# Pooling sums of x by accumulating DMAs from a permuted layout of x, in a non-local block with pyramid pooling

**Profile.** The page is one execution under the profiler, slowest core; times in us unless marked ns, Lnnn a source line. Parts: engine busy times, 40 slices in busy tenths (PEclk is TensorE's granted clock), DMA queues, the critical chain, the costliest instruction groups (busy, mean ns, idle before and its releaser), DMA issues. The chain is left out here.

```text
span 298.8 us, 3395 instructions; the slowest of 8 cores (292.6 to 298.8 us)
## 1 busy us (share of the span) xinstructions
PE 276.8 (93%) x1016; PEld 185.2 (62%) x1016; DVE 266.0 (89%) x507; ACT 201.7 (68%) x330; POOL 99.7 (33%) x99
## 2 busy tenths in 40 slices
PE   7979797989989989999899979999999897999993
PEld 7757485747755667567555658666765575555551
DVE  0556859998999999999999998999999999999952
ACT  1338779569659647995498926896589438970674
POOL 1039991605033262332653171364524300000000
PEclk9999979999999999999999997999999999999998
DMA  5599000000005600055002730026300000151255
GB/s 151 163 281 319 18 2 0 2 1 0 0 2 202 234 4 1 0 192 217 32 0 82 251 110 0 1 112 219 111 0 0 2 0 0 55 213 66 110 219 219
DMA packets 10354, 26.83 MB, mean 90 GB/s; under 512 B 1504, under 2 KB 2144, under 8 KB 10336
## 3 DMA queue, kind: packets, MB, share of 16 engines
q1 hardware_dynamic: 9216, 26.22, 25.1%
q10 hardware_dynamic: 1120, 0.40, 0.6%
HBM read 13.51 MB, written 13.11 MB: 89 GB/s over the span
## 5 line engine op out<-in xcount | busy, mean ns | idle before, releaser
L520 PE MATMUL banks<-probs,gT_scaled 100*128 100x400 f32 (+1 forms) x256 | 91.5, 501 | 1.1 <-DVE probs L1387 1.0
L1015 ACT ACTIVATE probs<-banks,neg_max 125x800 f32<-125x800 f32 x64 | 58.8, 922 | 36.1 <-DVE neg_max L1312 34.0
L520 PEld LDWEIGHTS banks<-probs,gT_scaled 100*128 100x128 f32 (+1 forms) x256 | 47.8, 189 | 35.9 <-issue 4.0
L1387 DVE SCALAR_TENSOR_TENSOR probs<-pair_probs,ratio,probs 100x800 f32<-100x800 f32 x64 | 68.0, 1087 | 0.0
L512 PE MATMUL banks<-theta_hi,phi_hi 128*125 128x400 f32 x128 | 54.1, 422 | 8.7 <-DVE y_sb L1396 3.8
L535 PE MATMUL banks<-y_sb,Ww_scaled 128*128 128x400 f32 x128 | 46.3, 503 | 2.0 <-ACT theta L1002 1.0
L475 PE MATMUL banks<-x_ring,tw_sb 128*128 128x400 f32 x128 | 45.8, 502 | 1.6 <-ACT probs L1015 1.0
L513 PE MATMUL banks<-theta_lo,phi_hi 128*125 128x400 f32 x128 | 44.7, 349 | 0.0
L514 PE MATMUL banks<-theta_hi,phi_lo 128*125 128x400 f32 x128 | 44.7, 349 | 0.0
L382 POOL TENSOR_TENSOR theta_lo<-theta,theta_hi 128x800 fp32r<-128x800 f32 x14 | 28.9, 2066 | 47.2 <-ACT theta_hi L1007 47.1
L343 POOL TENSOR_TENSOR pair_sums<-x_ring 128x800 f32<-128x800 f32 x14 | 26.1, 1872 | 38.2 <-DMA x_ring<-in_x 38.2
(11 more groups left out here) (69 smaller groups left out, 301.7 us busy)
## 6 DMA issues: line engine op xcount, KB each, us to landing
x_ring<-in_x SPq DMA_DIRECT2D x32, 400.0 KB, 4.8
out<-x_ring SPq DMA_DIRECT2D x32, 400.0 KB, 2.5
tw_sb<-in_theta_wT ACTq DMA_DIRECT2D x1, 128.0 KB, 6.3
gw_sb<-in_g_wT ACTq DMA_DIRECT2D x1, 128.0 KB, 7.8
Ww_sb<-in_W_wT ACTq DMA_DIRECT2D x1, 128.0 KB, 8.2
tb_sb<-in_theta_b ACTq DMA_DIRECT2D x1, 0.5 KB, 8.8
gb_sb<-in_g_b ACTq DMA_DIRECT2D x1, 0.5 KB, 9.2
bn<-in_bn_params ACTq DMA_DIRECT2D x1, 5.0 KB, 7.8
```

Source lines behind the costliest of these rows:

```text
L520: nc.tensor.matmul(banks[:, Y_AT[b][c], 0:CW], gT_scaled[0:rows(t), b % 2, t * P:(t + 1) * P], probs[0:rows(t), b % 2, t, chunk(c)], start ...
L1015: nc.scalar.activation(pairs_of(probs[0:WL, b % 2, t, half(h)]), score_ps(b, t, h)[0:WL], ACT.Exp, bias=neg_max[0:WL, b % 2, t:t + 1], acc ...
L1387: nc.vector.scalar_tensor_tensor(out=probs[0:WK, b % 2, t, half(h)], in0=pair_probs[0:WK, b % 2, t // 2, half(h)], scalar=ratio[0:WK, b % ...
```

**Old kernel.**

| | before |
|---|---|
| time, median of 3 | 300.38 us (300.08 to 300.78) |
| span of the profiled execution, slowest core | 298.8 us |
| spans of the 8 cores | 292.6 to 298.8 us |
| PE busy | 276.8 us (93%) |
| DVE busy | 266.0 us (89%) |
| ACT busy | 201.7 us (68%) |
| POOL busy | 99.7 us (33%) |
| DMA, mean | 90 GB/s, 26.83 MB |
| chain that ended last | PE 25%; DVE 13%; issue 4%; ACT 1% |

**Task.**

```python
def psp(feats):                       # feats [n, c, t, v] = [64, 128, 64, 25]
    f = feats.reshape(n * v, c, t)
    outs = []
    for s in (1, 4, 8, 16):
        p = f.reshape(n * v, c, s, t // s).mean(axis=-1)
        outs.append(p.reshape(n, c, s * v))
    return jnp.concatenate(outs, axis=-1)

g_x = psp(conv1x1(x, g_w, g_b))       # x [64, 256, 64, 25]
phi = g_x
g_perm = jnp.swapaxes(g_x, 1, 2)
theta = jnp.swapaxes(conv1x1(x, theta_w, theta_b).reshape(B, C2, T * V), 1, 2)
f = softmax(einsum('bnc,bcs->bns', theta, phi), axis=-2)
y = softmax(einsum('bns,bsc->bnc', f, g_perm), axis=-2)
y = jnp.swapaxes(y, 1, 2).reshape(B, C2, T, V)
z = conv1x1(y, W_w, W_b) + x
z = (z - bn_mean) * (rsqrt(bn_var + eps) * bn_gamma) + bn_beta   # per channel
return relu(z)
```

**Modification.** The host lays the positions of images 1 to 7 of each core out so that the four members of a pooling window stand 400 apart: the 1600 positions are four parts of 400, and the sum of the parts is the array of pooling sums. Image 0 stays as it was; the host puts the output back in order. In the kernel, SyncE loads part 0 of an image into `quad_sums` (two buffers now), and GpSimd issues three transfers that add parts 1 to 3 from DRAM to it, each one waiting for the one before. The sums on GpSimd and `pair_sums` go. The loads and stores of x stay.

```diff
--- before.py
+++ after.py
@@ -55,8 +55,7 @@
 
         x_ring = sb("x_ring", [P, XBATCHES * CH, N])
 
-        pair_sums = sb("pair_sums", [P, CH, N // 2])
-        quad_sums = sb("quad_sums", [P, CH, FINE])
+        quad_sums = sb("quad_sums", [P, 2, CH, FINE])
         phi = sb("phi", [P, PHI])
         fold = sb("fold", [P, 2 * WK + WK + 2 * V + V])
         level_1_scale = sb("level_1_scale", [P, V])
@@ -169,8 +168,8 @@
         bn_step = sem("bn_step")
         consts_ready = sem("consts_ready")
         first_quads_ready = sems("first_quads_ready", 2)
-        pairs_ready = sems("pairs_ready", CH)
-        quads_ready = sem("quads_ready")
+        quad_landed = sems("quad_landed", 2)
+        quad_added = sems("quad_added", 2)
         g_ready = sem("g_ready")
         phi_fine_ready = sem("phi_fine_ready")
         fold_step = sem("fold_step")
@@ -255,6 +254,12 @@
             return after
 
         LANDED = 2 * 16
+        QUAD_ADDED = (WINDOW - 1) * 16
+
+        def quad_turn(b):
+
+            return (b - 1) // 2
+
         FINE_COLS, LEVEL_1_COLS = slice(0, FINE), slice(FINE, PHI)
         QUAD = 2
 
@@ -269,6 +274,10 @@
                 for pair in range(2):
                     sp.dma_start(x_half(b, h)[:, half(pair)], x_dram[b, :, h, half(pair)]
                                  ).then_inc(x_landed[b % XBATCHES][h], 16)
+
+            def load_quad_part(b):
+                after(g_ready, b - 1)
+                sp.dma_start(quad_sums[:, b % 2], x_dram[b, :, :, 0:FINE]).then_inc(quad_landed[b % 2], 16)
 
             def store(b, k):
                 h, pair = k // 2, k % 2
@@ -281,32 +290,39 @@
                                  ).then_inc(first_landed[h][pair], 16)
             for h in range(CH):
                 sp.wait_ge(first_landed[h][1], 16)
+            load_quad_part(1)
             load_x(1, 1)
             load_x(1, 0)
+            load_quad_part(2)
             load_x(2, 0)
             load_x(2, 1)
+            load_quad_part(3)
             load_x(3, 1)
             load_x(3, 0)
             store(0, 3)
             store(0, 2)
+            load_quad_part(4)
             load_x(4, 1)
             store(0, 1)
             store(0, 0)
             load_x(4, 0)
             store(1, 3)
             store(1, 2)
+            load_quad_part(5)
             load_x(5, 1)
             store(1, 0)
             store(1, 1)
             load_x(5, 0)
             store(2, 0)
             store(2, 1)
+            load_quad_part(6)
             load_x(6, 0)
             store(2, 3)
             store(2, 2)
             load_x(6, 1)
             store(3, 3)
             store(3, 2)
+            load_quad_part(7)
             load_x(7, 1)
             store(3, 0)
             store(3, 1)
@@ -336,19 +352,13 @@
             fold_a, fold_b = fold[:, 0:2 * WK], fold[:, 2 * WK:3 * WK]
             fold_c, fold_d = fold[:, 3 * WK:3 * WK + 2 * V], fold[:, 3 * WK + 2 * V:]
 
-            def pair_half(b, h):
-                after(x_landed[b % XBATCHES][h], LANDED * landings(b))
-                after(quads_ready, b - 1)
-                src = x_half(b, h)
-                nc.gpsimd.tensor_tensor(pair_sums[:, h, :], src[:, 0::2], src[:, 1::2], ALU.add
-                                        ).then_inc(pairs_ready[h], 1)
-
-            def quads(b):
-                after(g_ready, b)
-                for h in range(CH):
-                    after(pairs_ready[h], b)
-                nc.gpsimd.tensor_tensor(quad_sums[:], pair_sums[:, :, 0::2], pair_sums[:, :, 1::2],
-                                        ALU.add).then_inc(quads_ready, 1)
+            def add_quad_part(b, k):
+                if k == 1:
+                    after(quad_landed[b % 2], 16 * (quad_turn(b) + 1))
+                else:
+                    after(quad_added[b % 2], QUAD_ADDED * quad_turn(b) + 16 * (k - 1))
+                nc.gpsimd.dma_start(quad_sums[:, b % 2], x_dram[b, :, :, k * FINE:(k + 1) * FINE],
+                                    accum_op=ALU.add).then_inc(quad_added[b % 2], 16)
 
             def level_1_phi(b):
                 after(phi_fine_ready, b + 1)
@@ -394,59 +404,59 @@
             nc.gpsimd.affine_select(out=ident[:], in_=ident[:], compare_op=ALU.not_equal, fill=1.0, base=0,
                                     pattern=[[-1, P]], channel_multiplier=1).then_inc(ident_made, 1)
             level_1_phi(0)
-            pair_half(1, 0)
-            pair_half(1, 1)
-            quads(1)
+            add_quad_part(1, 1)
+            add_quad_part(2, 1)
             save_level_1_lo(0)
+            add_quad_part(1, 2)
             bn_power()
-            pair_half(2, 0)
+            add_quad_part(2, 2)
+            add_quad_part(1, 3)
+            add_quad_part(2, 3)
             save_theta_lo(1, 1)
-            pair_half(2, 1)
-            quads(2)
             level_1_phi(1)
+            add_quad_part(3, 1)
             save_phi_lo(1)
             save_theta_lo(1, 0)
-            pair_half(3, 0)
-            pair_half(3, 1)
-            quads(3)
+            add_quad_part(3, 2)
             save_level_1_lo(1)
             level_1_phi(2)
+            add_quad_part(3, 3)
             save_phi_lo(2)
             save_level_1_lo(2)
             level_1_phi(3)
             save_theta_lo(2, 1)
             save_theta_lo(2, 0)
+            add_quad_part(4, 1)
             save_theta_lo(3, 1)
             save_phi_lo(3)
+            add_quad_part(4, 2)
             save_level_1_lo(3)
             save_theta_lo(3, 0)
-            pair_half(4, 1)
-            pair_half(4, 0)
-            quads(4)
+            add_quad_part(4, 3)
             level_1_phi(4)
+            add_quad_part(5, 1)
             save_theta_lo(4, 1)
             save_theta_lo(4, 0)
+            add_quad_part(5, 2)
             save_phi_lo(4)
-            pair_half(5, 1)
-            pair_half(5, 0)
-            quads(5)
+            add_quad_part(5, 3)
             save_level_1_lo(4)
             level_1_phi(5)
+            add_quad_part(6, 1)
             save_theta_lo(5, 1)
             save_phi_lo(5)
+            add_quad_part(6, 2)
             save_theta_lo(5, 0)
-            pair_half(6, 0)
             save_level_1_lo(5)
-            pair_half(6, 1)
-            quads(6)
+            add_quad_part(6, 3)
             save_phi_lo(6)
+            add_quad_part(7, 1)
             save_theta_lo(6, 1)
             save_theta_lo(6, 0)
+            add_quad_part(7, 2)
             level_1_phi(6)
-            pair_half(7, 1)
             save_level_1_lo(6)
-            pair_half(7, 0)
-            quads(7)
+            add_quad_part(7, 3)
             save_theta_lo(7, 1)
             save_phi_lo(7)
             level_1_phi(7)
@@ -482,15 +492,15 @@
                 after(first_quads_ready[pair], CH)
                 cols = slice(pair * FINE // 2, (pair + 1) * FINE // 2)
                 for h in range(CH):
-                    mm = nc.tensor.matmul(banks[:, G_AT[0], cols], gw_sb[:, h, :], quad_sums[:, h, cols],
+                    mm = nc.tensor.matmul(banks[:, G_AT[0], cols], gw_sb[:, h, :], quad_sums[:, 0, h, cols],
                                           start=(h == 0), stop=(h == CH - 1))
                 if pair == 1:
                     mm.then_inc(g_ready, 1)
 
             def make_g(b):
-                after(quads_ready, b)
+                after(quad_added[b % 2], QUAD_ADDED * (quad_turn(b) + 1))
                 for h in range(CH):
-                    mm = nc.tensor.matmul(banks[:, G_AT[b], 0:FINE], gw_sb[:, h, :], quad_sums[:, h, :],
+                    mm = nc.tensor.matmul(banks[:, G_AT[b], 0:FINE], gw_sb[:, h, :], quad_sums[:, b % 2, h, :],
                                           start=(h == 0), stop=(h == CH - 1))
                 mm.then_inc(g_ready, 1)
 
@@ -1416,7 +1426,7 @@
                 cols = slice(pair * FINE // 2, (pair + 1) * FINE // 2)
                 after(first_landed[h][pair], 16)
                 nc.vector.tensor_reduce(
-                    quad_sums[:, h, cols], x_half(0, h)[:, half(pair)].rearrange("p (w k) -> p w k", k=WINDOW),
+                    quad_sums[:, 0, h, cols], x_half(0, h)[:, half(pair)].rearrange("p (w k) -> p w k", k=WINDOW),
                     AX.X, ALU.add).then_inc(first_quads_ready[pair], 1)
 
             def first_theta_lo(h):
@@ -1843,7 +1853,13 @@
     nc = _bacc.Bacc("TRN2", target_bir_lowering=False, num_devices=1, dynamic_dma_scratch_size=SCRATCH)
     x = _np.asarray(inputs["x"])
     per_core = x.shape[0] // CORES
-    shards = [_np.ascontiguousarray(x[i * per_core:(i + 1) * per_core]) for i in range(CORES)]
+    images, channels, n = x.shape[0], x.shape[1], x.shape[2] * x.shape[3]
+    window = x.shape[2] // POOLS[-1]
+    flat = x.reshape(images, channels, n)
+    laid = flat.reshape(images, channels, n // window, window).swapaxes(2, 3).reshape(images, channels, n).copy()
+    laid[::per_core] = flat[::per_core]
+    laid = laid.reshape(x.shape)
```

(6 more changed lines are left out.)

**Outcome.** The kernel now needs 21.6% more time.

The changed kernel takes 366.48 us against 300.38, a ratio of 1.216 (95% interval 1.208 to 1.225): 66 us slower, far outside the range.

A forecast was written before the change was run, and what follows sets the result against it. TensorE (93% busy) and DVE (89%), each in fixed order, were taken to bound the kernel. Opening 5.5 + loads 1.3 - slack 1.5 - quieter GpSimd 0.5 gave about +5 us: 305.3 us, range 301.5 to 312.

The forecast's parts named there:

- the reason for the opening: Opening: sums of image 1 move onto TensorE's path through three chained accumulating transfers, landing at 34 us; G 5.5 us later.
- The 5.5 us for each addition: Opening, image 1: each accumulating 400 KB transfer lands in 5.5 us, estimated from a plain load's 4.8 us.
- that bad case: Opening: if each accumulating transfer takes 8 us, the opening loses 10 us or more.
- The 1.5 us that TensorE's slack was to take back: From 30 to 38 us: TensorE idles 2.0 us there, which takes back perhaps 1.5 us of the loss.
- The 1.3 us for the later loads of image 1: Opening: loads of image 1 behind the first quarter add up to 1.3 us, 400 KB at 319 GB/s.
- the other outcomes: Opening: landings within 3.7 us give about 299.5 us in all; 8 us each lose 10 us or more; faster 0.12.
- The quieter GpSimd: Whole span: about 37 us of pair and quad sums leave GpSimd, busy a third of it; 0.5 us gained.
- the traffic rival: Follow-ups' rival: bytes and slow accumulation themselves cost the time; 345 us or more with part 0 early; no chance given.

**Why the prediction was wrong.**

**The direction and the reason for the opening were right; the size and the reach of the loss were not.** I forecast 305.3 us (301.5 to 312) and it was 366.48, 66.1 us slower instead of 4.9. The opening cost about 11 to 14 us of that instead of 5 (14.2 us were left when the loss from image 4 on was cured, and 10.8 of them went with the opening's additions); the other 52 us, from image 4 on, had no term in my sum.

**Main cause, missed: the additions stand in GpSimd's in-order list ahead of other images' work, and wait there for a part 0 that SyncE issues late.** I had written, of the opening, that GpSimd waits in its queue for each landing ahead of the low parts of theta and phi, and then gave that wait no term in the sum, without a reason, and did not ask what it does from image 4 on. GpSimd makes these low parts for every image, and TensorE can't start an image's scores without them. The first addition of image 4 stood ahead of image 3's theta_lo and waited for part 0, which SyncE issued only at 105.0 us, behind two stores of image 0: GpSimd stood still for 25.5 us, and TensorE idled 11.7. The same came back at the additions of images 5 to 7. Over the whole span TensorE waited 39.2 us for these low parts of GpSimd's, and before the change for none of them. With the loads of part 0 moved ahead of the stores in SyncE's list, and the same 28 transfers, the kernel took 314.1 us: 52 of the 66 us back from the order of one list. With the additions moved behind the low parts in GpSimd's list instead, it took 337.1 us: 29 us back. The waits for low parts were gone, but the sums themselves came 2.8 to 5.7 us late at each of images 4 to 7, 15.9 us in all. So the order costs in two ways, and an early part 0 cures both.

**The 5.5 us for each addition were about right for the second and third (6.2 and 5.5 us) and wrong for the first (11.8 us).** G of image 1 started 13.0 us late, where I had 5.5; 6.3 of the missing 7.5 us are this first landing. I had said that the opening loses 10 us or more if each takes 8 us: the mean was 7.8, so that bad case came true, by one landing and not by all three. The first was issued at 17.4 us into DMA engines that were full to 30 us; I had seen that share and still took the median landing of a load. With an eighth of its bytes it took 10.2 us, and with part 0 early and the 1.6 MB of loads of image 2 issued later at most 8.9: these loads cost it 2.9 us or more, and seven eighths of its own bytes 1.6. How the rest divides wasn't measured. With images 1 to 3 summed by GpSimd again, on top of an early part 0, the time went from 314.1 to 303.3 us, so the opening's additions cost 10.8 us.

**The 1.5 us that TensorE's slack was to take back came out as nothing.** G of images 1 and 2 started 13.0 us later, each, and image 3's 14.8. The 1.3 us for the later loads of image 1 can't be seen by themselves: TensorE's 11.4 us of idle time ahead of G of image 1 were ended by the sums, not by x.

**The length of a landing, on which I had hung the other outcomes, was a small part of the whole.** I had made the outcome hang on 3.7, 5.5 or 8 us per addition. The median landing was 5.6 us, as forecast, and cutting it to 3.6 with an eighth of the bytes left the time at 352.4 us.

**The quieter GpSimd** (0.5 us of gain) can't be seen: GpSimd was busy 80.0 us instead of 99.7, since each addition takes 1.2 us of it to issue, and nothing on the chain became shorter by it.

**A low clock added to each hole.** PE's busy time rose from 276.8 to 286.1 us for the same 1016 matmuls. In these windows of the changed kernel (after the length PE, PEld, DVE, ACT, POOL busy, clock, DMA share, GB/s) TensorE is idle, and the granted clock goes down to half speed (0.50), the 1.2 GHz level:

```profile
30.00:36.00 6.00, 0.07 (x1) 0.00 (x0) 1.97 (x5) 0.70 (x3) 2.73 (x3) 0.65 0.79 133
36.00:41.00 5.00, 0.00 (x0) 0.00 (x0) 0.00 (x0) 0.00 (x0) 2.67 (x3) 0.50 1.03 163
```

The G of image 1 that follows takes 3.03 us where it took 1.51 before the change. The Trainium skill, "TensorE: Matmul & The Clock Gate", Part 1, says that an idle TensorE falls to 1.2 GHz and sustained work brings 2.4 GHz back. With 0.50 after an idle stretch from 30 us on, where it was 1.00 while TensorE worked at 27 to 30 us, the trace agrees.

**Open:** the last 3 us (303.3 against 299.9 us, ratio 1.011), with part 0 early and images 1 to 3 summed by GpSimd. In that profile they appear at one place: TensorE idles 3.6 us for the x of image 7. SyncE waited 41.8 us in all for stores to land before it could load over them, where it had waited 23.3 before the change. That points at the remaining extra transfers slowing stores and loads, the traffic rival on a small part; no kernel tested it alone.

**What to carry to other kernels.**

Before moving work from an engine to transfers, write down for each wait that it brings which instructions stand behind it in the same in-order list, and what in the issuing list stands ahead of the transfer that ends it; a wait off the critical path puts whatever is behind it onto the path. Issue the first transfer of a chain where nothing unrelated, such as a store of an older image, is ahead of it, and put each waiting issue where its wait has already ended. Price a landing by the load on the DMA engines at its moment, not by the median over the span: 11.8 us against 5.6 here.

**What the runs showed of the hardware.**

- A 400 KB accumulating transfer took 5.0 to 11.8 us to land in the changed kernel, with a median of 5.6, and one of 50 KB with as many rows 2.9 to 10.2, with a median of 3.6: with an eighth of the bytes the median falls by about a third. The Trainium skill, "DMA: Bandwidth & Descriptors", section "Anatomy of one DMA — SWDGE (gpsimd) path", has, for a transfer issued by GpSimd, a fit of 2.0 us plus the bytes at 436 GB/s, by which an estimate for 400 KB would be 2.9 us. No run here came near it with 400 KB, and the measurement decides.
- From 36 to 41 us, with nothing but accumulating transfers under way, the DMA engines were full (share 1.03) at 163 GB/s, where loads alone had filled them at 319 GB/s before the change. At half the rate for the same share, such transfers take about twice the engine time for each byte that the profile counts. Whether the addition costs this or the shorter rows (1.6 KB against 3.2 KB for x) wasn't taken apart. The sums over the changed kernel say the same, 2.2 times for each MB (queue, kind, packets, MB, share of the 16 engines; q0 has the additions, q1 SyncE's loads and stores):

```profile
q1 hardware_dynamic: 11120, 29.09, 23.9%
q0 software_dynamic: 5712, 8.60, 15.6%
```
- Each accumulating transfer took GpSimd 1.2 us to issue, almost the 1.5 us of an addition of 128x800 on it. As three of them replaced three additions, GpSimd got only 19.7 us back.
